# Projecting edge attributes inside the second attention pass, with GpSimd's key gathers moved twelve units earlier

## The chip, the cores and the metric

The program runs on one core of a Trainium2 chip, as one launch. Its time is the device time in microseconds (us) of that core. The engines have queues of their own and meet through semaphores: PE (TensorE, matmuls), DVE (VectorE), ACT (ScalarE), POOL (GpSimd) and SP (SyncE, which here only issues DMAs). "Full clock" is 2.4 GHz on TensorE, "half clock" 1.2 GHz; the profile writes the granted clock as 1.0 and 0.5.

## The reference

Four graph layers over one graph of 6250 nodes and 200000 edges sorted by destination, 96 features each, with a layer norm after each. Layers 1 and 3 are an average and two convolutions (sums over edges that depend on the two ends alone); layer 0 and layer 2 are attention passes. Layer 2 is the one that reads the edge attributes:

```python
def _L2_gnn_ref(x, edge_index, edge_attr, Wq, bq, Wk, bk, We, be, Wv, bv):
    ...
    Q_h = (x @ Wq + bq).reshape(N, H, D)
    K_h = (x @ Wk + bk).reshape(N, H, D)
    V_h = (x @ Wv + bv).reshape(N, H, D)
    E = (edge_attr @ We + be).reshape(-1, H, D)
    ...
    score = src * dest / jnp.sqrt(jnp.asarray(D, x.dtype))
    score = score * E
    score = jnp.exp(jnp.clip(score.sum(-1, keepdims=True), -5.0, 5.0))
    msg = V_h[src_idx] * score
    wV = jax.ops.segment_sum(msg, dst_idx, num_segments=N)
    Z = jax.ops.segment_sum(score, dst_idx, num_segments=N)
    h_out = wV / (Z + 1e-06)
```

## The kernel before

Edges stand in tiles of 128, one edge per partition. The tiles are laid out as 1616 steps; a *group* is 4 steps, a *body* 4 groups (16 steps), and each of the two attention passes runs 101 bodies. The order of the work on every engine is written out by hand in that engine's function, with semaphore waits; nothing is scheduled by a tool.

The stages, in order of time:

1. Set-up, and the projection of layer 0 into a table in DRAM (`table[0]`, rows of 400 bytes).
2. DVE sorts keys of all edges (`sort_keys`, with PE transposes) and makes tables of steps (`list_tables`).
3. The **building loop**: 280 *chunks* (70 bodies of `RING` = 4). For a chunk DVE makes 16 pairs of one-hot matrices with two instructions (`build_hot`, L1502), PE multiplies them (L803, 16 bf16 matmuls), ACT copies four banks to bf16 (L980) and SP stores the chunk in `alist` (L467). In the first 264 chunks the loop also projects edge attributes, 6 tiles a chunk: SP loads them (L462), PE transposes them (`turn_attributes`, L747), DVE copies the transposes out (L1513), PE multiplies by `we` (`project_attributes`, L756), ACT copies the result (L986) and SP stores it in `eproj` (L472).
4. **Pass 0**, the attention of layer 0 (`body0`).
5. Norms, a pass over the built lists (L868, L884), two projections.
6. **Pass 2**, the attention of layer 2 (`body2`). POOL gathers the rows of `table[1]` by source, one indirect DMA of 128 rows a step (L662), into four group buffers; it may fill a buffer for the next body when `msgs[q]` says that DVE has read it. SP loads a group's projected attributes from `eproj` (L570, here four DMAs of 48 KB). For each group DVE multiplies gathered keys by queries (L1736), multiplies by the attributes (L1741, from the SBUF tile `eattr`), reduces and clips the logits, makes the one-hot of a later group (L1093) and the messages (L1553); PE turns a one-hot (L712), sums messages (L738) and spreads queries to the edges of a group two groups ahead (L731).
7. Two more passes over the lists with their projections, and the last norm.

POOL also prepares pass 0. The rows that pass 0 needs are gathered by source from `table[0]` in 202 *units* of 8 steps (L652, two buffers `kept_rows`), and SP moves each full buffer to `fetch` in DRAM (`keep_unit`, L436). POOL may begin unit n when the store of unit n-2 has landed. Where in SP's queue the stores stand is fixed: 38 in the sort, then the three DMAs that store the sorted keys, 6 more, 2 ahead of the building loop, 60 in it (one after each body), and 96 in pass 0, one after each of its first 96 loads of a body. Body i of pass 0 needs units 2i and 2i+1. In POOL's own queue 35 gathers of sorted keys (`gather_step_keys`, L641) stand ahead of unit 44 (`KEYS_AFTER`). DVE waits for them before it can make the lists (L1475).

## Time and profile before

| | us |
|---|---|
| median of three runs (lowest, highest) | 7145.31 (7138.61, 7156.49) |
| the profiled execution | 7140.16 |
| its span | 7138.4 |
| first chunk of the building loop to the end of its last one-hot | 780.6 to 1851 |
| pass 0 | 1858 to 3029 |
| pass 2 | 3767 to 5857 |

| engine | busy, us | share of the span |
|---|---|---|
| PE | 5287.0 | 74% |
| DVE | 4679.5 | 66% |
| ACT | 2246.1 | 31% |
| POOL | 3556.4 | 50% |

The page cuts the span into 40 equal slices of 178 us; a digit is the busy share in tenths. The building loop lies in slices 5 to 11, pass 0 in 11 to 17, pass 2 in 22 to 33. A row of the timeline gives the start, the length, the engine and line, the operation, the tiles written and read, and, in brackets, how long the engine was idle before it and what ended that. A row of the groups of instructions gives the count, then busy us and mean ns of one, then the idle time before them and its releasers.

### The profile page before, as it was taken

What the parts mean: (1) busy time and instruction counts of PE and PEld (TensorE: products, weight loads), DVE (VectorE), ACT (ScalarE), POOL (GpSimd) and SP (SyncE); (2) the same over time, 40 slices, a digit from 0 to 9 for tenths busy, and PEclk for the clock granted to TensorE, in tenths of its full rate; (3) what the DMA queues carried; (4) which work ended last, traced back from release to release, by engine and by line L of the source; (5) the groups of instructions that cost most, each with busy time, mean ns of one, the idle gap of its engine ahead of it and who ended that gap; (6) DMA issues with size and microseconds to landing.
All of it is one profiled execution on the core that took longest, in us unless ns stands there. A gap on an engine that the chain in (4) does not pass through costs nothing.

```text
span 7138.4 us, 155243 instructions
## 1 busy us (share of the span) xinstructions
PE 5287.0 (74%) x41835; PEld 4566.6 (64%) x41836; DVE 4679.5 (66%) x13167; ACT 2246.1 (31%) x4238; POOL 3556.4 (50%) x3315
## 2 busy tenths in 40 slices
PE   1110588888899999849986666666666658998997
PEld 1110588888788888737765555555555546776776
DVE  5882688888999999963356565555555564334334
ACT  1000466667655555510013333333333322001000
POOL 4887765665377777400007777777777760000000
PEclk7555799999655555579985555555555557998998
DMA  4223899999655555448844444444444444885886
GB/s 70 57 64 77 214 333 333 335 332 334 190 142 144 143 142 144 119 130 267 267 156 115 115 114 114 114 114 114 113 113 114 114 108 158 267 267 185 267 267 209
DMA packets 1182448, 1244.83 MB, mean 174 GB/s; under 512 B 761685, under 2 KB 903669, under 8 KB 1182279
## 3 DMA queue, kind: packets, MB, share of 16 engines
q1 hardware_dynamic: 1051148, 998.28, 45.8%
q0 software_dynamic: 131232, 245.82, 14.6%
q8 instruction: 21, 0.34, 0.0%
q14 instruction: 47, 0.39, 0.0%
HBM read 925.59 MB, written 318.01 MB: 174 GB/s over the span
## 4 chain that ended last, share of the span: by engine, by line
POOL 29%; PE 29%; issue 14%; DVE 14%; DMA 6%; ACT 3%; DVEq 2%; SPq 2%; ACTq 0%; POOLq 0%
POOL gath L662 23%; PE ps L868 13%; PE ps L884 10%; POOL kept_rows L652 6%; DMA eattr<-in_edge_attr 6%; DVE acc L1114 4%; DVEq L371 2%; ACT tmp L980 2%; PE ps L747 1%; PE ps L691 1%; PE ps L756 1%; PE ps L803 1%; DVE logit L1578 1%; DVE logit L1591 1%; DVE dvals L1573 1%
## 5 line engine op out<-in xcount | busy, mean ns | idle before, releaser
L652 POOL DMA_INDIRECT kept_rows<-table,src_s x1616 | 1876.1, 1161 | 909.3 <-issue 475.1
L662 POOL DMA_INDIRECT gath<-table,src_s x1616 | 1609.6, 996 | 548.1 <-issue 491.9
L738 PE MATMUL ps<-msg,onehot_f 128*128 128x101 f32 (+1 forms) x6464 | 1570.3, 420 | 65.9 <-DVE msg L1553 30.4
L738 PEld LDWEIGHTS ps<-msg,onehot_f 128*128 128x128 f32 x6464 | 1373.1, 314 | 222.7 <-DVE msg L1553 222.7
L712 PE MATMUL ps<-ident_bf,onehot 128*128 128x128 bf16 x3232 | 465.5, 296 | 665.7 <-DVE onehot L1093 645.4
L868 PE MATMUL ps<-qp,tab 128*128 128x288 bf16 x6120 | 849.9, 287 | 141.5 <-DVEq L1085 141.3
L1638 DVE TENSOR_REDUCE msg<-ps 128x96 f32<-128x288 f32 x873 | 399.3, 457 | 818.6 <-PE ps L884 740.5
L969 ACT ACTIVATE onehot_f<-onehot 128x512 f32<-128x512 bf16 x808 | 881.1, 1091 | 0.0
L1114 DVE TENSOR_TENSOR acc<-acc,ps 128x101 f32 (+1 forms) x3232 | 826.6, 256 | 39.3
L868 PEld LDWEIGHTS ps<-qp,tab 128*128 128x128 bf16 x6120 | 599.3, 98 | 296.2 <-issue 142.0
L973 ACT ACTIVATE msg<-logit 128x16 f32<-128x16 f32 (+1 forms) x808 | 179.8, 222 | 1922.2 <-DVE logit L1750 1424.9
L1736 DVE TENSOR_TENSOR tab<-gath,ps 128x384 f32<-128x384 f32 x404 | 223.9, 554 | 852.1 <-DMA gath<-table,src_s 846.2
L712 PEld LDWEIGHTS ps<-ident_bf,onehot 128*128 128x128 bf16 x3232 | 268.9, 126 | 749.7 <-DVE onehot L1093 727.2
L980 ACT ACTIVATE tmp<-ps 128x512 bf16<-128x512 f32 x1120 | 577.7, 604 | 300.7 <-PE ps L803 290.8
L884 PE MATMUL ps<-qp,tab 128*128 x4608 | 661.6, 287 | 0.0
L884 PEld LDWEIGHTS ps<-qp,tab 128*128 128x128 bf16 x4608 | 451.4, 98 | 115.8
L963 ACT ACTIVATE onehot_t<-ps 128x512 bf16<-128x512 bf16 x808 | 500.9, 620 | 9.9 <-PE ps L712 9.9
L731 PE MATMUL ps<-qp,onehot_t 128*128 x4848 | 483.1, 279 | 1.5 <-ACT onehot_t L963 1.5
L731 PEld LDWEIGHTS ps<-qp,onehot_t 128*128 128x128 bf16 x4848 | 464.3, 144 | 18.1 <-issue 2.1
L1553 DVE TENSOR_TENSOR msg<-gath,msg 128x384 f32<-128x384 f32 x808 | 445.6, 551 | 3.4 <-ACT msg L973 3.4
L756 PE MATMUL ps<-we,tab 97*128 97x96 f32 x3168 | 427.5, 287 | 4.1 <-DVE tab L1513 0.9
L756 PEld LDWEIGHTS ps<-we,tab 97*128 97x128 f32 x3168 | 395.8, 201 | 15.5 <-DVE tab L1513 13.4
(270 smaller groups left out, 6598.7 us busy)
## 6 DMA issues: line engine op xcount, KB each, us to landing
tab<-alist SPq DMA_DIRECT2D x612, 320.0 KB
tab<-alist SPq DMA_DIRECT2D x576, 256.0 KB
alist<-tmp SPq DMA_DIRECT2D x280, 512.0 KB
fetch<-kept_rows SPq DMA_DIRECT2D x202, 400.0 KB, 3.1
gath<-fetch SPq DMA_DIRECT2D x404, 200.0 KB
eattr<-eproj SPq DMA_DIRECT2D x1616, 48.0 KB
eattr<-in_edge_attr SPq DMA_DIRECT2D x264, 288.0 KB
eproj<-tab SPq DMA_DIRECT2D x264, 288.0 KB
```

The lines of the kernel that those rows point to most:

```text
L652: pool.indirect_dma_start(kept_rows[:, n % 2, t, :], None, table[0], bass.IndirectOffsetOnAxis(ap=src_s[:, s:s + 1], axis=0)).then_inc(gat ...
L662: pool.indirect_dma_start(gath[:, q * GROUP + j, 0:2 * D], None, table[1], bass.IndirectOffsetOnAxis(ap=src_s[:, s:s + 1], axis=0)).then_i ...
L712: m = nc.tensor.transpose(ps[:, 0, :].bitcast(BF16)[:, t * P:t * P + P], onehot[:, q, t // 2, :, t % 2], ident_bf[:, :])
L731: m = mm(ps[:, bank, t * width:(t + 1) * width], onehot_t[:, t, :], part[:, bass.ds(w[t], width)], start=(n == 0), stop=(n == len(qparts) ...
L738: m = mm(ps[:, 6 + q % 2, t * PITCH:t * PITCH + width], onehot_f[:, q, t, :], source(t), start=True, stop=True)
L756: m = mm(ps[:, 6 + h, t * D:(t + 1) * D], eattr_t[:, h * ET // 2 + t, :], we[:, :], start=True, stop=True)
L868: m = mm(ps[:, half, 0:3 * D].rearrange("p (n c) -> p n c", n=3), stream[u][:, hi - u * UNIT_PAIRS, :], qp[:, :, hi * PITCH:hi * PITCH + D ...
L884: m = mm(ps[:, 2 + u, 0:3 * D].rearrange("p (n c) -> p n c", n=3), stream[u][:, UNIT_PAIRS + t, :], qp[:, :, bass.ds(at[t], D)], start=(t ...
L963: nc.scalar.activation(onehot_t[:, :, :], ps[:, 0, :].bitcast(BF16)[:, 0:GROUP * P].rearrange("p (j e) -> p j e", j=GROUP), ACT.Copy).then ...
L969: nc.scalar.activation(onehot_f[:, q, :, :].rearrange("p (u h) d -> p u d h", h=2), onehot[:, q, :, :, :], ACT.Copy).then_inc(onehot_f_rea ...
L980: nc.scalar.activation(made[:, r, j * 4 * P:(j + 1) * 4 * P], ps[:, j, :], ACT.Copy).then_inc(bank_free[j], 1)
L1114: a = v.tensor_tensor(acc[:, bass.ds(w[t], width)], acc[:, bass.ds(w[t], width)], ps[:, 6 + q % 2, t * PITCH:t * PITCH + width], ALU.add)
```

## The change

The projection leaves the building loop and stands in pass 2. There, for each group of 4 tiles, SP loads the raw attributes where it loaded the projected ones; PE turns them (4 f32 transposes into bank 1), ACT copies the transposes out, PE multiplies them by `we` (into bank 4 or 5), and DVE reads the product there, in PSUM. `eproj`, its stores and its 264 block loads are gone. SP's stores of kept units stand elsewhere: 28 in the sort, 4 after the key stores, 2 ahead of the building loop, 46 in it (two after every three bodies), and 122 in pass 0 (five after every four bodies, and two at its end). POOL's key gathers stand ahead of unit 32. DVE, at the head of pass 2, waits for the stores of `table[1]` and sets a row of ones (the bias row) in `eattr_t`.

```diff
-ET = 6
-E_BODIES = -(-REACHED // (ET * RING))
-KEPT_SORT, KEPT_KEYS, KEPT_LISTS, KEPT_BUILD = 38, 6, 2, 60
+KEPT_SORT, KEPT_KEYS, KEPT_LISTS = 28, 4, 2
+KEPT_BUILD = LBODIES // 3 * 2
...
@@ SP: the building loop
-            def serve_body(i):
+            def store_body(i):
                 for r in range(RING):
-                    n = sp.snap(i * RING + r)
-                    sp.wait_ge(bank_full[5], n + 1)
-                    load_attributes(r, n * ET + 2 * ET)
-                    store_chunk(r, n)
-                    store_projected(r, n)
+                    store_chunk(r, sp.snap(i * RING + r))
             with sp.Fori(0, KEPT_BUILD // 2, 1) as i:
-                for half in range(2):
-                    serve_body(sp.snap(i * 2 + half))
-                    keep_unit(sp.snap(i + (KEYS_AFTER + KEPT_LISTS) // 2), half)
+                for part in range(3):
+                    store_body(sp.snap(i * 3 + part))
+                    if part:
+                        keep_unit(sp.snap(i + (KEYS_AFTER + KEPT_LISTS) // 2), part - 1)
...
@@ SP: pass 0
-            with sp.Fori(0, pairs, 1) as k:
-                for half in range(2):
-                    load_body(sp.snap(k * 2 + (1 + half)))
-                    keep_unit(sp.snap(k + KEPT_AHEAD // 2), half)
+            rounds = (ITERS - 1) // 8
+            with sp.Fori(0, rounds, 1) as k:
+                unit = 0
+                for b in range(8):
+                    load_body(sp.snap(k * 8 + (b + 1)))
+                    for _ in range(2 if b % 4 == 3 else 1):
+                        keep_unit(sp.snap(k * 5 + (KEPT_AHEAD // 2 + unit // 2)), unit % 2)
+                        unit += 1
...
@@ SP: pass 2
-                    sp.wait_ge(link[q][1], k + ITERS)
+                    sp.wait_ge(e_turned, k * GROUPS + (q + 1 - GROUPS))
@@ PE
+            def turn_attributes(q, n, e16):
+                pe.wait_ge(eloaded[q], e16)
+                if not isinstance(n, int) or n:
+                    pe.wait_ge(e_copied, n)
+                for t in range(GROUP):
+                    m = nc.tensor.transpose(ps[0:D, 1, t * P:(t + 1) * P], eattr[:, q * GROUP + t, :], ident[:, :])
+                m.then_inc(e_turned, 1)
+            def project_attributes(q, n, read):
+                pe.wait_ge(e_copied, n + 1)
+                if read is not None:
+                    pe.wait_ge(link[(q + 2) % GROUPS][1], read)
+                for t in range(GROUP):
+                    m = mm(ps[:, 4 + q % 2, t * D:(t + 1) * D], eattr_t[:, q % 2, t, :], we[:, :], start=True, stop=True)
+                m.then_inc(e_projected, 1)
...
@@ ACT: pass 2, slot2
                     copy_turned(c, i + n)
+                    copy_attributes(c, (i - ITERS + n) * GROUPS + c if isinstance(i, int) else act.snap((i - ITERS + n) * GROUPS + c))
@@ DVE
             await_act("q2_1")
+            dve.wait_ge(s_table, TABLE_STORED[1])
+            chain(v.memset(eattr_t[D:D + 1, :, :, :], 1.0))
...
-                    v.tensor_tensor(prod[:, :, :], prod[:, :, :], eattr[:, q * GROUP:(q + 1) * GROUP, :], ALU.mult).then_inc(link[q][1], 1)
+                    v.tensor_tensor(prod[:, :, :], prod[:, :, :], ps[:, 4 + q % 2, 0:GROUP * D].rearrange("p (j c) -> p j c", j=GROUP), ALU.mult).then_inc(link[q][1], 1)
```

On PE, one group's work in the loop of pass 2 stands so before; L712 turns the one-hot of group 2, L738 sums group 0, L731 spreads queries for group 2 (the first of its twelve):

```order
L712 MATMUL ps<-ident_bf,onehot 128x128 [waits onehot_ready2]
L712 MATMUL ps<-ident_bf,onehot 128x128 x3
L738 MATMUL ps<-msg,onehot_f 128x104 [waits onehot_f_ready0,msgs0]
L738 MATMUL ps<-msg,onehot_f 128x104 x3
L371 ISA
L371 TENSOR_LOAD rows
L731 ISA [waits turned_sb2]
L731 MATMUL ps<-qp,onehot_t 128x96
```

And so in the change, where the lines are L689, L715 and L708, and the new ones L725 and L734:

```order
L689 MATMUL ps<-ident_bf,onehot 128x128 [waits onehot_ready2]
L689 MATMUL ps<-ident_bf,onehot 128x128 x3
...
L725 MATMUL ps<-ident,eattr 96x128 [waits e_copied]
L725 MATMUL ps<-ident,eattr 96x128 x3
L715 MATMUL ps<-msg,onehot_f 128x104 [waits onehot_f_ready0,msgs0]
L715 MATMUL ps<-msg,onehot_f 128x104 x3
...
L734 MATMUL ps<-we,tab 128x96 [waits link0_1,e_copied]
L734 MATMUL ps<-we,tab 128x96 x3
```

The attributes' transposes stand between the turned one-hot and the sums, their projection between the sums and the spread; both are of the group two ahead.

On SP, the queue ahead of the building loop and its first chunk, before (`fetch<-kept_rows` is the store of a unit, `key_dram` the sorted keys, `lrow` tables of lists, `alist` a chunk):

```order
L436 DMA fetch<-kept_rows 128x2x400 x38
L443 DMA key_dram<-qp 128x13x128
L444 DMA key_dram<-qp 128x13x1
L446 DMA key_dram<-qp 1x1
L436 DMA fetch<-kept_rows 128x2x400 x6
L452 DMA lrow_dram<-onehot_f 128x15x1 x2
...
L462 DMA eattr<-in_edge_attr 128x6x96 x2
L436 DMA fetch<-kept_rows 128x2x400 x2
```

and in the change:

```order
L431 DMA fetch<-kept_rows 128x2x400 x28
L438 DMA key_dram<-qp 128x13x128
L439 DMA key_dram<-qp 128x13x1
L441 DMA key_dram<-qp 1x1
L431 DMA fetch<-kept_rows 128x2x400 x4
L447 DMA lrow_dram<-onehot_f 128x15x1 x2
...
L431 DMA fetch<-kept_rows 128x2x400 x2
```

The key stores are behind 28 unit stores, not 38, and no attribute load stands ahead of the loop.

On POOL, the change has the key gathers behind 256 kept gathers (32 units of 8); before, they were behind 352 (44 units):

```order
L629 DMA kept_rows<-table,src_s 128x100 x256
L618 DMA tab<-key_dram,onehot_f 128x129 x35
L629 DMA kept_rows<-table,src_s 128x100 x1360
```

So 96 kept gathers, twelve units, have gone from ahead of the key gathers to behind them.

## Rows read from the trace of the kernel before

**Rows 1.** The page: busy tenths in 40 slices, granted clock, DMA share.

```profile
PE   1110588888899999849986666666666658998997
...
DVE  5882688888999999963356565555555564334334
...
POOL 4887765665377777400007777777777760000000
PEclk7555799999655555579985555555555557998998
```

**Rows 2.** Busy time by stage: building loop, its last chunks, pass 0, pass 2.

```profile
core 0: us, PE busy (x) PEld busy (x) DVE busy (x) ACT busy (x) POOL busy (x), PEclk, DMA share, GB/s
780.60:1815.00 1034.40, 886.49 (x8945) 840.54 (x8946) 874.48 (x1056) 711.75 (x1578) 621.07 (x493) 0.93 1.06 330
1821.00:1851.00 30.00, 18.54 (x212) 15.15 (x210) 29.88 (x27) 27.99 (x56) 0.00 (x0) 0.83 0.61 249
1858.00:3029.00 1171.00, 1078.94 (x8081) 977.54 (x8078) 1104.30 (x5262) 665.20 (x1214) 769.57 (x752) 0.56 0.51 137
3767.00:5857.00 2090.00, 1424.37 (x9680) 1222.08 (x9680) 1240.14 (x4015) 667.62 (x1211) 1599.28 (x1612) 0.53 0.44 114
```

**Rows 3.** POOL, groups of instructions: sort to unit 32, pass 0, pass 2.

```profile
L652 POOL DMA_INDIRECT kept_rows<-table,src_s x256 | 366.5, 1432 | 80.7 <-issue 80.7
...
L652 POOL DMA_INDIRECT kept_rows<-table,src_s x744 | 760.2, 1022 | 310.1 <-issue 210.6 <-DMA fetch<-kept_rows 99.5
...
L662 POOL DMA_INDIRECT gath<-table,src_s x1573 | 1562.3, 993 | 479.1 <-issue 479.1
```

**Rows 4.** Timeline around the key gathers: POOL, then DVE.

```profile
575.36 0.94 POOL L652 DMA_INDIRECT kept_rows<-table,src_s  x1 [0.30 <-issue]
...
697.70 0.94 POOL L641 DMA_INDIRECT tab<-key_dram,onehot_f  x1 [0.30 <-issue]
...
740.14 0.95 POOL L641 DMA_INDIRECT tab<-key_dram,onehot_f  x1 [0.30 <-issue]
...
580.84 0.18 DVE L1472 TENSOR_SCALAR onehot_f<-onehot_f 128x35 int32<-128x35 f32 x1
742.99 0.17 DVE L1475 TENSOR_SCALAR onehot_f<-tab 128x15 int32<-128x15 int32 x1 [161.96 <-DMA tab<-key_dram,onehot_f]
```

**Rows 5.** Timeline of DVE in the building loop's last chunks, which carry no attributes.

```profile
1834.90 1.22 DVE L1502 TENSOR_TENSOR onehot_f<-iota,tab 128x2048 bf16<-128x2048 bf16 x1
1836.04 1.21 DVE L1502 TENSOR_TENSOR gath<-iota,tab 128x2048 bf16<-128x2048 bf16 x1
1837.17 1.22 DVE L1502 TENSOR_TENSOR onehot_f<-iota,tab 128x2048 bf16<-128x2048 bf16 x1
```

**Rows 6.** Timeline inside the loop, with attributes: POOL, then DVE.

```profile
1318.32 0.94 POOL L652 DMA_INDIRECT kept_rows<-table,src_s  x1 [0.30 <-issue]
...
1321.84 1.93 POOL L652 DMA_INDIRECT kept_rows<-table,src_s  x1 [0.30 <-issue]
...
1325.32 2.78 POOL L652 DMA_INDIRECT kept_rows<-table,src_s  x1 [0.30 <-issue]
...
1321.72 1.23 DVE L1502 TENSOR_TENSOR onehot_f<-iota,tab 128x2048 bf16<-128x2048 bf16 x1
1324.93 1.21 DVE L1502 TENSOR_TENSOR onehot_f<-iota,tab 128x2048 bf16<-128x2048 bf16 x1
1326.07 1.22 DVE L1502 TENSOR_TENSOR gath<-iota,tab 128x2048 bf16<-128x2048 bf16 x1
```

**Rows 7.** Timeline of one group in pass 2: POOL, DVE, PE.

```profile
4603.17 1.09 POOL L662 DMA_INDIRECT gath<-table,src_s  x1 [0.30 <-issue]
...
4602.88 0.56 DVE L1741 TENSOR_TENSOR tab<-tab,eattr 128x384 f32<-128x384 f32 x1
...
4604.73 0.61 PE L712 MATMUL ps<-ident_bf,onehot 128*128 128x128 bf16 x4 [1.51 <-DVE onehot L1093]
4605.36 2.04 PE L738 MATMUL ps<-msg,onehot_f 128*128 128x104 f32 x8
4607.19 1.17 PE L731 MATMUL ps<-qp,onehot_t 128*128 x12
```

**Rows 8.** PE at half clock after pass 2: f32 transposes and matmuls of a projection.

```profile
5901.26 1.73 PE L680 MATMUL ps<-ident,gath 128*96 128x128 f32 x7 [34.12 <-ACT gath L943]
5903.03 3.31 PE L691 MATMUL ps<-w3a,gath 96*128 96x96 f32 x14
5906.13 1.70 PE L680 MATMUL ps<-ident,gath 128*96 128x128 f32 x7
...
5903.00:5933.00 30.00, 29.72 (x130) 0.50 0.00 0
```

**Rows 9.** PE alone in stretches of the sort: busy, granted clock, DMA share, GB/s.

```profile
233.80:236.80 3.00, 3.00 (x13) 0.50 0.17 34
...
236.90:240.30 3.40, 0.00 (x0) 0.99 0.19 34
```

More of the change, by code:

```diff
@@ L521, in _ @@
                 load_rows(q, 0)
[L522 to L527 removed]
+            rounds = (ITERS - 1) // 8
[6 more added lines that the diff above has]
+                        unit += 1
+            for i in range(rounds * 8 + 1, ITERS):
                 load_body(i)
+                for n in range(KEPT_AHEAD + rounds * 10 + (i - rounds * 8 - 1), KEPT if i == ITERS - 1 else KEPT_AHEAD + rounds * 10 + (i - rounds * 8)):
+                    if n < KEPT:
+                        keep_unit(n, n % 2)
             def load_unit(u, w, more):
@@ L823, in _ @@
                 pe.wait_ge(s_lcols[k], len(LTURNS) // 2)
-            for a, b, attributes in ((0, E_BODIES, True), (E_BODIES, LBODIES, False)):
-                with pe.Fori(a, b, 1) as i:
-                    for r in range(RING):
-                        build_chunk(r, i, attributes)
+            with pe.Fori(0, LBODIES, 1) as i:
+                for r in range(RING):
+                    build_chunk(r, i)
             pe.wait_ge(s_wrap, 64)
@@ L906, in slot2 @@
                 c = (q + 2) % GROUPS
+                keep = (lambda x: x) if isinstance(i, int) else pe.snap
+                group = keep((i - ITERS + n) * GROUPS + c)
                 if not (last and q >= 2):
                     turn(c, i + n, i + n)
+                    turn_attributes(c, group, keep((i - ITERS + n + 1) * (16 * GROUP)))
                 pe.wait_ge(msgs[q], i + 1)
@@ L911, in slot2 @@
                 if not (last and q >= 2):
+                    project_attributes(c, group, i + 1)
                     spread_rows(c, i + n, now + n * BODY + c * GROUP)
@@ L980, in copy_chunk, with copy_attributes @@
                     nc.scalar.activation(made[:, r, j * 4 * P:(j + 1) * 4 * P], ps[:, j, :], ACT.Copy).then_inc(bank_free[j], 1)
-                if attributes:
-                    act.wait_ge(e_stored[r % 2], act.snap(i * 32 + (r // 2 * 16 + 16)))
-                    n2 = act.snap(n1 + 1)
-                    for h in range(2):
-                        act.wait_ge(bank_full[6 + h], n2)
-                        nc.scalar.activation(eout[:, r % 2, h * ET // 2:(h + 1) * ET // 2, :], ps[:, 6 + h, 0:ET // 2 * D].rearrange(
-                            "p (j c) -> p j c", j=ET // 2), ACT.Copy).then_inc(bank_free[6 + h], 1)
+            def copy_attributes(q, n):
+                act.wait_ge(e_turned, n + 1)
+                if not isinstance(n, int) or n > 1:
+                    act.wait_ge(e_projected, n - 1)
+                nc.scalar.activation(eattr_t[0:D, q % 2, :, :], ps[0:D, 1, :].rearrange("p (j e) -> p j e", j=GROUP),
+                                     ACT.Copy).then_inc(e_copied, 1)
             project(0)
@@ L998, in _ @@
                                          ACT.Copy).then_inc(s_lcols[1], 1)
-            for a, b, attributes in ((0, E_BODIES, True), (E_BODIES, LBODIES, False)):
-                with act.Fori(a, b, 1) as i:
-                    i16 = act.snap(i * 16 + 16)
-                    for r in range(RING):
-                        copy_chunk(r, i, i16, attributes)
+            with act.Fori(0, LBODIES, 1) as i:
+                i16 = act.snap(i * 16 + 16)
+                for r in range(RING):
+                    copy_chunk(r, i, i16)
             def slot0(q, i, last=False):
@@ L1531, in _ @@
                 build_hot(r, r * CH)
-            for a, b, attributes in ((0, E_BODIES, True), (E_BODIES, LBODIES - 1, False)):
-                with dve.Fori(a, b, 1) as i:
-                    for r in range(RING):
-                        build_chunk(r, i, attributes)
+            with dve.Fori(0, LBODIES - 1, 1) as i:
+                for r in range(RING):
+                    build_chunk(r, i)
             for r in range(RING):
-                build_chunk(r, LBODIES - 1, False, last=True)
-            for r in range(2):
-                dve.wait_ge(e_stored[r], 32 * E_BODIES + 16)
+                build_chunk(r, LBODIES - 1, last=True)
             for r in range(RING):
```

86 lines of the change are left out of this document (19 added, 67 removed).

## The prediction

> **What bounds the kernel now.** I read the page's slices first, then the busy time by stage, then the rows around each place that the diff touches. No engine is full over the whole span; each stage has a bound of its own [rows 1].
>
> In the building loop the DMA engines are full (share 1.06 at 330 GB/s), DVE works 874 of 1034 us [rows 2]. A chunk takes 1034.4 / 264 = 3.92 us there. The last chunks carry no attributes: DVE issues a one-hot instruction every 1.135 us (1834.90 to 1837.17 for two), so a chunk is 2.27 us, with DVE busy 29.88 of 30 us and a DMA share of 0.61 [rows 2, 5].
>
> In pass 0 DVE is busy 94% and PE 92%, at half clock mostly (0.56) [rows 2]. POOL is nearly a bound as well: 93 units (x744) take 760.2 + 310.1 = 1070.3 us, 11.51 each, one a body. Of that only 99.5 / 93 = 1.07 us is waiting for a store; the unit itself needs 8 x 1.326 = 10.6 us [rows 3].
>
> In pass 2 POOL is the bound: it waits for nothing but its own 0.30 us of issue, and 16 x (0.993 + 0.304) = 20.75 us is the body [rows 3]. PE is idle 1.51 us of each group of 5.19 us [rows 7].
>
> Ahead of the loop DVE stands still for 161.96 us, until 742.99, for the key gathers. They began at 697.70, directly behind a kept gather: POOL was late, not the keys [rows 4].
>
> **The change part by part.** The sum is made against the profiled execution, 7140.2 us, which is 5 us under the median.
>
> *Key gathers.* 256 kept gathers end at 575.3, so unit 32 began at 575.4; DVE had its step numbers at 581.0 [rows 3, 4]. POOL now comes to the key gathers at about 577: SP holds the store of unit 28 until the sort is over and the keys are stored, which delays unit 30 by an estimated 2 us (three more DMAs to issue). They start at 581, not 697.7, and DVE goes on 116.7 us earlier. SP stores the keys as soon as the sort is over, before DVE has its step numbers, so nothing else is late. **-117 us**; if POOL were later by a whole unit, some 12 us, -105.
>
> *Building loop.* Of each of 264 chunks go six transposes, twelve matmuls, two copies on DVE, two on ACT, one load and one store of 288 KB. On DVE, PE, ACT and SP alone the loop would be 280 x 2.27 = 636 us. But POOL must still bring 46 units in it, 368 gathers, and SP stands at their stores. Here the gathers meet DVE. A gather lasts 0.94 us when DVE does nothing of note. The one at 1321.84, issued 0.12 us into a one-hot instruction, ended 0.82 us behind that instruction's end; the one at 1325.32, issued 0.39 us into one, ended 0.81 us behind the end of the next [rows 6]. Against one-hot instructions without a break, a gather that is let in at one end finishes 0.82 us later, the next is issued 0.30 us later, 0.07 us into the second instruction, and gets in at that one's end: one gather in two instructions, 2.27 us. While DVE works its 636 us, POOL makes 636 / 2.27 = 280 gathers; the other 88 take 1.25 us each, in 110 us for which SP waits at a store and DVE soon has no room. So the loop is 746 us. Before it was 1070 us (780.6 to 1851). **-324 us**. Bounds: 636 us if gathers get in more easily (-434); if each misses one end more (3.41 us), 187 are made in the 636 us and 181 x 1.25 = 226 us are left, 862 us (-208). I take the middle, since 0.07 us is nearer to the 0.12 of the row than to the 0.39.
>
> *Pass 0.* Twenty-six units more are left for it. Five units in four bodies are 5 x 10.6 = 53.0 us against 4 x 11.51 = 46.0: POOL becomes the bound, 24 times 7.0 us, +168; up to two units are in hand when it begins, some 16 us. **+152 us**. Bounds: 8 x 1.25 = 10.0 us a unit throughout, less 21 us in hand, gives +75; if a whole unit stands beside four bodies each time, 24 x 10.6 = +254.
>
> *Pass 2.* The new wait and memset at its head cost DVE about 1 us (an estimate), and the first groups some 3 us each on PE; POOL has 16 gathers (21 us) to make meanwhile, which covers both. In the loop each group adds on PE 4 transposes and 8 f32 matmul instructions (4 tiles). At half clock seven transposes take 1.77 us and fourteen matmuls 3.10 us [rows 8], so these are 1.01 and 1.77 us, 2.78 us against 1.51 us of idle time. The group on PE would be 0.63 + 1.83 [rows 7] + 0.97 (the spread, estimated as its 1.17 less 0.20 of drain) + 2.78 = 6.2 us, over POOL's 5.19. At full clock the same group would be about half of that, and POOL stays the bound. So this term hangs on the clock. In the building loop, where PE had transposes, f32 and bf16 matmuls in turn, 0.93 was granted [rows 2]. Against that, the projection behind pass 2 kept PE busy 29.72 of 30 us on f32 transposes and matmuls, at 0.50 all the time [rows 8]. The new group mixes both with bf16 work. I take it that the clock goes up and down, often enough: while PE is behind it has no idle time, and it needs the full clock only about a third of the time to keep 5.19 us. ACT was busy 668 of 2090 us [rows 2]; its added copy, an estimated 0.6 us for each of 404 groups, makes that 910. The loads have the sizes that they had. **0 us**, bounds -78 and +412 (1.02 us x 404 groups).
>
> The bound below nothing is this: a gather in each group is held by DVE's L1741, which reads two SBUF tiles. It ends at 4603.44, the gather issued at 4603.17 at 4604.26, 0.82 us later [rows 7]. In the change that instruction reads PSUM. If the held time (0.993 - 0.945 us, x 1616) is given back, that is -78. I count nothing for it, since the groups then draw closer and the one-hot of L1093 comes in the way of the next gather.
>
> Sum: -117 - 324 + 152 + 0 = -289, 6851 us for the profiled execution, **6856** beside the median.
>
> What a page says of the last term stands apart. By the Trainium skill, "SBUF — State Buffer", section "Who interferes with whom", a DVE instruction with two SBUF inputs contends with a GpSimd instruction that reads SBUF, and one with at most one SBUF input, outside the two-port modes, does not. By that rule L1741 leaves the gathers alone from now on, which is the rival of 6778 us below; the row agrees with its first half.
>
> **Rivals.** (a) *Pass 2 is bound by PE at half clock*, slower than before. For it speak the 30 us at 0.50 [rows 8] and the 0.56 of pass 0, where PE was busy 92% [rows 2]. Price: up to 1.02 x 404 = 412 us, 7268 us; with the full clock a little too rare, half of that, 7062. It decides when PE's mean group passes 5.19 us, and the whole ends above the kernel before only from 5.91 us (289 / 404 = 0.72 us more), so only if nearly all of the pass is at half clock. Against it: in the sort PE does only f32 transposes; 13 of them took 3.00 us, and the clock was 0.99 in the 3.4 us behind them [rows 9]. Chance 16%, half of it above the old time.
>
> The Trainium skill, "TensorE: Matmul & The Clock Gate", section "Part 4: PE-mode transpose", says that transposes do not count as busy for the clock. By that rule the transposes added would not help the clock up, and (a) is likelier; the clock in the sort speaks against the rule.
>
> (b) *The loop is not held by POOL*: gathers get in whenever, 636 us, so 6746. The gathers of 1.9 and 2.8 us speak against it. 10%.
>
> (c) *Pass 2's gathers are freed*: 6856 - 78 = 6778. 13%.
>
> (d) *SP's double stores stand in series*. SP cannot issue the loads of the next body while it waits for two units in a row; then pass 0 gets +254, not +152: 6958. For it speaks that SP's queue is strictly in order; against it, that in three of four bodies POOL gets ahead and the second unit is partly there. 11%.
>
> **How the numbers follow.** The forecast has 50%, its own range 6790 to 6930. The rivals have 16, 10, 13 and 11. A measurement of this kernel can tell 0.3% from no change, 7124 to 7167. Slower: half of (a), 8%. Within: 2%, the middle of (a). Faster: 90%. For the range I leave out the upper half of (a), and below, what (b) and (c) would make together: **6720 to 7070**.
>
> **What the profile of the changed kernel would show.** DVE's wait for the keys ends at about 626 us. The loop lasts 750 us; POOL has hardly an idle moment in it but for issue, its gathers there last about 1.97 us where one-hots run without a break, and SP waits at the unit stores. Pass 0 takes about 1320 us, 13.2 us a body, POOL without waits for stores, DVE under 85% busy. Pass 2 takes 2090 us, PE over 85% busy or at a clock well above 0.53, POOL idle for issue alone. I am wrong if pass 2 grows with POOL waiting for DVE's messages and the clock at 0.5; if the loop lasts as long as DVE's 636 us; or if pass 0 keeps its 11.5 us a body.

## The result, and the profile after

| | before | after |
|---|---|---|
| median, us | 7149.92 (7138.61 to 7156.49, 4 runs) | 6816.73 (6801.28 to 6819.62, 4 runs) |
| ratio | | 0.9535, 95% interval 0.9522 to 0.9548 |
| profiled execution, span | 7138.4 | 6816.8 |
| mean granted clock of PE | 0.711 | 0.788 |

The changed kernel was measured once more with the last batch of experiments: 6831.13 us (6830.27 to 6841.48, 4 runs), ratio 0.9566 (0.955 to 0.9582). The two profiled executions differ by 22.9 us in their spans, 21.8 of it in the building loop, by one event that comes with the experiments. That the 14 us between the two medians come from it too is likely and not shown, since only the profiled execution has a trace.

The spans differ by 321.6 us. Taken apart at the first and last instructions of each stage in the two timelines:

| stretch | before | after | difference | predicted |
|---|---|---|---|---|
| start to DVE's first step behind the key gathers | 742.99 | 630.22 | -112.8 | -117 |
| from there to the first one-hot of the loop | 37.6 | 36.9 | -0.7 | 0 |
| building loop | 1070.3 | 726.4 | -343.9 | -324 |
| to the first group of pass 0 | 9.5 | 15.4 | +5.9 | 0 |
| pass 0, first to last group | 1158.6 | 1338.2 | +179.6 | +152 |
| to the first group of pass 2 | 752.0 | 761.9 | +9.9 | 0 |
| pass 2, first to last group | 2091.1 | 2028.5 | -62.6 | 0 |
| to the end | 1276.4 | 1279.2 | +2.8 | 0 |

The page after, against [rows 1]: busy tenths in 40 slices, granted clock, and the chain that ended last.

```profile
PE   2111556678878777399978888888888869998997
...
DVE  5886888878888788733366666666666663334334
...
POOL 3887888867777777000047777777777730000000
PEclk7555776755555555699979989899999969998998
...
POOL 46%; PE 27%; issue 14%; DVE 10%; SPq 1%; DMA 1%; ACT 1%; DVEq 0%; POOLq 0%; ACTq 0%
POOL gath L639 23%; POOL kept_rows L629 23%; PE ps L840 14%; PE ps L856 10%; DVE qp L1343 2%; DVE qp L1344 2%; PE ps L668 2%; PE ps L741 1%; PE ps L657 1%; POOL tab L618 0%; SPq L389 0%; DVE tab L1639 0%; DVE tmp L1137 0%; DVE node L1141 0%; DVE node L1134 0%
```

POOL works in every stage in which it has gathers, and its two lines of gathers are 46% of the chain. The clock of pass 2, fives in its slices before, is mostly eights and nines.

Busy time by stage after, against [rows 2]: building loop, pass 0, pass 2.

```profile
core 0: us, PE busy (x) PEld busy (x) DVE busy (x) ACT busy (x) POOL busy (x), PEclk, DMA share, GB/s
690.00:1390.00 700.00, 422.57 (x4298) 352.59 (x4299) 611.26 (x537) 548.48 (x1074) 588.65 (x351) 0.71 0.70 253
1405.00:2707.00 1302.00, 1037.64 (x7805) 941.02 (x7805) 1056.25 (x5062) 641.59 (x1172) 976.90 (x959) 0.56 0.50 137
3445.00:5480.00 2035.00, 1669.50 (x14311) 1477.38 (x14311) 1249.70 (x4025) 880.77 (x1602) 1509.75 (x1574) 0.91 0.46 117
```

In the loop the DMA share has gone from 1.06 to 0.70, and DVE works 611 of 700 us. In pass 0 DVE is down from 94% to 81%; POOL is busy 977 us, and with 0.30 us of issue for each of 959 gathers (288 us) it has no more than 37 of 1302 us left. In pass 2 PE works 245 us more than in [rows 2], in 55 us less, and is still idle 18% of the time.

The key gathers after, against [rows 4]: timeline of POOL, then of DVE.

```profile
581.05 1.64 POOL L629 DMA_INDIRECT kept_rows<-table,src_s  x1 [0.30 <-issue]
584.95 0.94 POOL L618 DMA_INDIRECT tab<-key_dram,onehot_f  x1 [2.26 <-DVEq L1066]
```
```profile
583.95 0.18 DVE L1453 TENSOR_SCALAR onehot_f<-onehot_f 128x35 int32<-128x35 f32 x1
630.22 0.17 DVE L1456 TENSOR_SCALAR onehot_f<-tab 128x15 int32<-128x15 int32 x1 [46.09 <-DMA tab<-key_dram,onehot_f]
```

POOL now waits for DVE's step numbers, 2.26 us, and DVE for the gathers 46.09 us and not 161.96. The step numbers themselves came at 583.95, 3 us later than before. Of the 4 us short of the prediction these are 3; the rest is the 0.8 us from their end to the first key gather.

One-hots and gathers in the loop, against [rows 6]: timeline of POOL and DVE after.

```profile
859.92 1.22 DVE L1482 TENSOR_TENSOR onehot_f<-iota,tab 128x2048 bf16<-128x2048 bf16 x1
859.99 1.97 POOL L629 DMA_INDIRECT kept_rows<-table,src_s  x1 [0.30 <-issue]
...
861.05 1.22 DVE L1482 TENSOR_TENSOR gath<-iota,tab 128x2048 bf16<-128x2048 bf16 x1
862.19 1.22 DVE L1482 TENSOR_TENSOR onehot_f<-iota,tab 128x2048 bf16<-128x2048 bf16 x1
862.26 1.96 POOL L629 DMA_INDIRECT kept_rows<-table,src_s  x1 [0.30 <-issue]
```

That is the picture of the prediction to the hundredth: one gather in two instructions, issued 0.07 us into one of them, 2.27 us apart, 1.97 us long. Of the loop's 362 gathers 263 took about 2 us, 95 about 0.94 us and four 1.1 to 1.3. Together 263 x 2.27 + 99 x 1.25 = 721 us of 726. The stalls are SP's, here in 300 us of the loop:

```profile
SPq L431 <- DMA kept_rows<-table,src_s: 110.5, 18, 13.9
```

GpSimd's gathers, against [rows 3]: the group in pass 0, then, from the page, the one of pass 2.

```profile
L629 POOL DMA_INDIRECT kept_rows<-table,src_s x965 | 983.5, 1019 | 327.2 <-issue 309.7 <-DMA fetch<-kept_rows 17.6
```
```profile
L639 POOL DMA_INDIRECT gath<-table,src_s x1616 | 1549.9, 959 | 551.9 <-issue 492.1
```

The wait for stores in pass 0 fell from 99.5 to 17.6 us. In pass 2 a gather takes 959 ns where it took 993.

### The profile page after: what moved, and what is told of

Its sections match the earlier page's. It is cut to its first block, busy times and chain, and to the rows that moved or that the text cites. A ratio compares the mean times of both kernels' runs of the same rounds, so it can differ in the third digit from the quotient of the medians.

```text
span 6816.8 us, 154026 instructions
## 1 busy us (share of the span) xinstructions
PE 5081.3 (75%) x41931; PEld 4357.1 (64%) x41932; DVE 4404.3 (65%) x12639; ACT 2281.9 (33%) x4114; POOL 3621.2 (53%) x3315
## 4 chain that ended last, share of the span: by engine, by line
POOL 46%; PE 27%; issue 14%; DVE 10%; SPq 1%; DMA 1%; ACT 1%; DVEq 0%; POOLq 0%; ACTq 0%
POOL gath L639 23%; POOL kept_rows L629 23%; PE ps L840 14%; PE ps L856 10%; DVE qp L1343 2%; DVE qp L1344 2%; PE ps L668 2%; PE ps L741 1%; PE ps L657 1%; POOL tab L618 0%; SPq L389 0%; DVE tab L1639 0%; DVE tmp L1137 0%; DVE node L1141 0%; DVE node L1134 0%
## 5 line engine op out<-in xcount | busy, mean ns | idle before, releaser
L629 POOL DMA_INDIRECT kept_rows<-table,src_s x1616 | 2000.5, 1238 | 541.3 <-issue 513.2
L639 POOL DMA_INDIRECT gath<-table,src_s x1616 | 1549.9, 959 | 551.9 <-issue 492.1
L715 PE MATMUL ps<-msg,onehot_f 128*128 128x101 f32 (+1 forms) x6464 | 1295.0, 364 | 42.1 <-DVE msg L1523 20.7
L715 PEld LDWEIGHTS ps<-msg,onehot_f 128*128 128x128 f32 x6464 | 1152.6, 268 | 112.6 <-DVE msg L1523 95.3
L689 PE MATMUL ps<-ident_bf,onehot 128*128 128x128 bf16 x3232 | 401.1, 263 | 508.3 <-DVE onehot L1074 486.2
L778 PE MATMUL ps<-gath,onehot_f 128*128 128x128 bf16 x4480 | 440.7, 270 | 289.7 <-DVE gath L1482 186.4
L778 PEld LDWEIGHTS ps<-gath,onehot_f 128*128 128x128 bf16 x4480 | 368.1, 122 | 362.2 <-DVE gath L1482 242.0
L689 PEld LDWEIGHTS ps<-ident_bf,onehot 128*128 128x128 bf16 x3232 | 232.4, 113 | 563.1 <-DVE onehot L1074 538.5
L941 ACT ACTIVATE onehot_t<-ps 128x512 bf16<-128x512 bf16 x808 | 502.2, 621 | 21.8 <-PE ps L689 21.7
L734 PE MATMUL ps<-we,tab 97*128 97x96 f32 x3232 | 479.8, 295 | 21.5 <-ACT tab L965 1.4
L734 PEld LDWEIGHTS ps<-we,tab 97*128 97x128 f32 x3232 | 429.4, 207 | 73.7 <-ACT tab L965 73.3
L708 PE MATMUL ps<-qp,onehot_t 128*128 x4848 | 450.1, 210 | 0.0
```

The source lines that it names most:

```text
L629: pool.indirect_dma_start(kept_rows[:, n % 2, t, :], None, table[0], bass.IndirectOffsetOnAxis(ap=src_s[:, s:s + 1], axis=0)).then_inc(gat ...
L639: pool.indirect_dma_start(gath[:, q * GROUP + j, 0:2 * D], None, table[1], bass.IndirectOffsetOnAxis(ap=src_s[:, s:s + 1], axis=0)).then_i ...
L689: m = nc.tensor.transpose(ps[:, 0, :].bitcast(BF16)[:, t * P:t * P + P], onehot[:, q, t // 2, :, t % 2], ident_bf[:, :])
L715: m = mm(ps[:, 6 + q % 2, t * PITCH:t * PITCH + width], onehot_f[:, q, t, :], source(t), start=True, stop=True)
L734: m = mm(ps[:, 4 + q % 2, t * D:(t + 1) * D], eattr_t[:, q % 2, t, :], we[:, :], start=True, stop=True)
L778: m = mm(ps[:, j, t * P:(t + 1) * P], hot_lo[:, r % 2, u, :, h], hot_d[:, r % 2, u, :, h], start=True, stop=True)
```

## The experiments

The kernel before took 7146.47 us (median) beside the first four kernels below (the halves, the twelve units, the quarter), 7134.09 beside the four on pass 2's operand and clock, and 7142.43 beside the other four. Stage times are read as in the table above.

**The two halves of the change, each alone.** The kernel before with the units' new counts (in its loop they stand after each of the first 46 bodies, not two in three), and the changed kernel with the old ones:

```diff
-KEPT_SORT, KEPT_KEYS, KEPT_LISTS, KEPT_BUILD = 38, 6, 2, 60
+KEPT_SORT, KEPT_KEYS, KEPT_LISTS, KEPT_BUILD = 28, 4, 2, 46
...
+                    for _ in range(2 if b % 4 == 3 else 1):
+                        keep_unit(...)
```

> The kernel before, with one part of the change: the units of rows stand as in the changed kernel (28, 4, 2 and 46; keys at unit 32; five unit stores per four bodies in pass 0). The attributes are still projected in the building loop and stored. My theory (the key gathers come 113 us earlier; the building loop is held by its transfers and by DVE, not by the units, so 14 units fewer buy nothing there; pass 0 is held by GpSimd's gathers, so 24 units more cost about 180 us; pass 2 is untouched): keys -113, loop 0 (1070 us), pass 0 +180, pass 2 0, so 7150 + 67 = about 7215 us. Rival A (the units of rows are what holds the loop of the kernel before as well): the loop gives 14 units x 8 gathers x 1.26 us = 141 us back, about 7075 us. Rival B (pass 0's 180 us in the changed kernel come from something else than the units): about 7035 us.

Measured: 7183.72 us, ratio 1.0052 (1.0035 to 1.0068): slower by 37 us. The keys gave 114, the loop 31.5 (1070.3 to 1038.8), pass 0 took 180, pass 2 nothing. The loop was not quite indifferent: with units a body takes 15.8 us, the bodies behind the last unit 13.6, so a unit cost 2.2 us there, and 14 fewer gave 31.

> The changed kernel with the old placing of the units (38, 6, 2 and 60; keys at unit 44; one unit store per body in pass 0): the move of the attributes alone. My theory (the changed loop goes at the pace of GpSimd's gathers: 726 us for 362 of them, 2.0 us each with their pauses): keys +113 us against the changed kernel; 480 gathers in the loop, which is 120 more at 1.25 to 2.0 us, +150 to +240; pass 0 -180 (back to 11.5 us a body); pass 2 stays at 20.1 us a body. Sum +83 to +173, 6900 to 6990 us. Rival (the gathers don't hold the loop): loop 636 to 726 us, so 6817 + 113 - 180 - (0 to 90) = 6660 to 6750 us, faster than the changed kernel.

Measured: 6894.57 us, ratio 0.9649 (0.9633 to 0.9665), 5 us under the range of the theory. The loop took 870.8 us, where the prediction's own way of counting, 636 + (480 - 280) x 1.25, gives 886; pass 0 went back to 1157.1 us, pass 2 stayed at 2025.8. So the attributes' move makes the gain, 252 us, and the units' move alone is a loss; together they give 311 to 333, some 100 more than the sum of the two, -252 + 37. The reason is the price of 14 units in the loop: 31 us while the transfers hold it, 870.8 - 726.4 = 144 us once they don't. The second is a matter of spread as well as of number. With a unit in every body a body of this loop takes 13.05 us (the median), where one without a wait takes 9.08: some 4 us a unit. In the changed kernel, with two units in three bodies, it is some 4 us for the two.

**Twelve units from the loop back to before the keys.**

```diff
-KEPT_SORT, KEPT_KEYS, KEPT_LISTS = 28, 4, 2
-KEPT_BUILD = LBODIES // 3 * 2
+KEPT_SORT, KEPT_KEYS, KEPT_LISTS = 38, 6, 2
+KEPT_BUILD = 34
```

> The changed kernel with 12 units taken out of the building loop and put back ahead of the key gathers (38, 6, 2 and 34; keys at unit 44), pass 0 as in the changed kernel. My theory (the 12 units cost GpSimd the same wherever they stand, and each of the two places is held by it): keys +113 us, loop -(96 gathers x up to 1.7 to 2.0 us) but not below its 636 us floor, so -80 to -90; sum +23 to +33, 6840 to 6850 us. Rival A (the loop isn't held by the gathers): loop 0, 6930 us. Rival B (moving the keys was worth nothing by itself, since something else holds DVE after them): 6727 to 6737 us.

Measured: 6919.44 us, ratio 0.9676 (0.966 to 0.9692). My theory fell, rival A's 6930 was nearer: 88 to 103 us slower than the changed kernel, not 23 to 33. The keys cost 120 us (DVE goes on at 750.27), but the loop took 723.6 us with 34 units where it took 726.4 with 46. Ahead of the keys a unit costs about 10 us; in the loop, at two in three bodies, it seems to cost next to nothing (some 2 us each, as the changed kernel measured again shows below).

**A quarter of the gathers, and none.**

```diff
-                for t in range(2 * GROUP):
+                for t in range(2):
```

> The changed kernel with only two of the eight row gathers of each unit; the other rows stay zero, so the sums of the first pass lack most of their rows. Every store of a unit keeps its size and its place. It takes the gathers' cost away and leaves the stores. My theory (gathers hold the loop and pass 0): loop 726 -> 636 to 660 us, pass 0 1338 -> 1158 to 1170 us, keys and pass 2 as they were, about 6817 - 75 - 175 = 6570 us. Rival (the unit stores, not the gathers, cost the time in pass 0, two of 393 KB in some bodies): pass 0 stays at 1338 us, with single bodies longer, about 6740 us.

Measured: 6665.95 us in one run. Pass 0 did as the theory said: 1153.8 us. The loop did the opposite: 759.7 us, longer with 89 gathers than with 362. POOL's group in the loop, then the timeline of POOL and DVE at one of these gathers:

```profile
L631 POOL DMA_INDIRECT kept_rows<-table,src_s x89 | 509.5, 5725 | 257.6 <-DMA fetch<-kept_rows 240.9 <-issue 16.8
```
```profile
1025.00 37.23 POOL L631 DMA_INDIRECT kept_rows<-table,src_s  x1 [11.60 <-DMA fetch<-kept_rows]
...
1060.18 1.22 DVE L1484 TENSOR_TENSOR gath<-iota,tab 128x2048 bf16<-128x2048 bf16 x1
1062.53 0.94 POOL L631 DMA_INDIRECT kept_rows<-table,src_s  x1 [0.30 <-issue]
```

One gather lasted 37 us. DVE ran one-hots back to back all that time; the last began at 1060.18 and ended at 1061.40, and the gather ended 0.82 us behind it. Eleven of the 89 gathers were held like this. Meanwhile SP stands at the unit's store, the chunk stores wait behind it, the ring of four chunks fills, and ACT, PE and DVE stop for some 11 us. Only then does the gather get in. Eleven stops of DVE of 10.9 to 11.4 us are 123 us, and the loop is 124 us longer than the 635.9 of the next kernel.

> The changed kernel without any of the eight gathers of a unit in GpSimd's queue (the key gathers and those of pass 2 stay); the unit stores stay, with zero rows, so the sums are wrong. With two of eight gathers the loop still took 760 us. My theory (not the number of gathers but each wait for one that VectorE's unbroken one-hots hold out costs the loop time, one gather was held out for 37 us): with none the loop falls to 636 us, pass 0 stays at about 1154 us, total about 6817 - 90 - 184 = 6540 us. Rival (the unit stores of 393 KB themselves, in one queue with the chunk stores, cost it): the loop stays at 726 to 760 us.

Measured: 6533.33 us in one run. The loop took 635.9 us and pass 0 1154.6. Busy time in the loop and in pass 0:

```profile
690.00:1290.00 600.00, 393.75 (x4228) 338.46 (x4229) 600.00 (x530) 545.57 (x1058) 0.00 (x0) 0.76 0.65 261
1320.00:2460.00 1140.00, 1053.33 (x7959) 956.37 (x7959) 1078.80 (x5171) 653.39 (x1194) 0.00 (x0) 0.57 0.37 115
```

DVE is busy 600.00 of 600 us. All 202 unit stores are still there, so the stores cost nothing; what lengthens the loop is waiting for gathers that DVE keeps out. It does not go by their number: the quarter run has as many units, thus as many of SP's waits, as the changed kernel. But its POOL stood idle for over 0.4 us ahead of 34 gathers of the loop, against 4 in the changed kernel, and only a gather behind such a wait was ever kept out for 37 us.

**The changed kernel again.**

> The changed kernel once more, unaltered, beside the next three. The three profiles of the last batch had a building loop of 744 to 746 us, where the first profile of the changed kernel had 726, with the same code in that stage. If that is the chip or the hour, it shows here too: some 6830 us and a loop of about 745 us, and the others are to be held against this one. If not: 6817 us, loop 726.

Measured: 6831.13 us, ratio 0.9566 (0.955 to 0.9582), loop 748.2 us. The difference to the first profile is one gather:

```profile
695.17 37.00 POOL L629 DMA_INDIRECT kept_rows<-table,src_s  x1 [5.01 <-DMA fetch<-kept_rows]
732.48 0.95 POOL L629 DMA_INDIRECT kept_rows<-table,src_s  x1 [0.31 <-issue]
```

Six profiles with the changed loop have exactly one such gather, always about 25 us into the loop: this one, the kernel with 34 units, and four below; where the loop has 46 units it took 741 to 748 us. The first profile of the changed kernel and the last kernel below have none, and 726.4 and 725.3 us. In each of the six one body of the loop takes 27.8 us in place of 9.1: one event is 18.7 us. Without it the loop with 34 units would be at about 705 us. (The unprofiled times of that kernel fit this, without showing it: 6928.87 beside the profiled 6931.98, then 6909.88 and 6910.02.) Both with the event, the 12 units are worth 748.2 - 723.6 = 24.6 us, 2 us each; with the keys, which come 117.8 us later (750.27 against 632.47), this makes 93 us, where the two profiled executions are 90.5 us apart and the medians 88. The 24.6 takes the longest of the five loops; with the shortest, 741, it is 17. All six held gathers, and the eleven of the quarter run, are the first behind a wait for a store; in these loops no gather issued 0.30 us behind the one before it took more than about 2 us. Why one first gather slips in (issued 0.23 us into a one-hot, in the first profile) and others don't (0.22 and 0.24 us) is open.

**The source of DVE's second factor in pass 2.**

```diff
-  v.tensor_tensor(prod[:, :, :], prod[:, :, :], ps[:, 4 + q % 2, 0:GROUP * D].rearrange(...), ALU.mult)
+  v.tensor_tensor(prod[:, :, :], prod[:, :, :], xres[:, 0:GROUP, :], ALU.mult)
```

> The changed kernel, in which VectorE's second multiplication of pass 2 takes its second factor from an SBUF tile of the same shape and not from the PSUM bank with the projected attributes; all else, the waits too, is left, so the messages of pass 2 are computed with the wrong factor. My theory (before the change, that multiplication read two SBUF operands and held GpSimd's gather back for as long as it ran; with an operand in PSUM it doesn't): pass 2 goes back from 20.13 to 20.75 us a body, +62 us, 6880 us. Rival (the 62 us came from something else: the granted clock of TensorE, 0.53 before and 0.91 after, or the longer contiguous loads of attributes): pass 2 stays at 20.13 us a body, 6817 us.

Measured: 6839.39 us, ratio 0.9583 (0.9567 to 0.9599); pass 2 20.16 us a body. My theory fell: against 6831 and 20.11 for the kernel measured again, the SBUF operand costs almost nothing here.

And the reverse in the kernel before, L1741 with `at_dst`, in PSUM, in place of `eattr`:

> The kernel before, in which VectorE's second multiplication of pass 2 takes its second factor from PSUM (the rows of the first factor once more) and not from the loaded attributes in SBUF; the attributes are loaded and waited for as before, and the messages of pass 2 are computed with the wrong factor. My theory: pass 2 goes from 20.76 to 20.13 us a body with TensorE's clock still at 0.53, 7150 - 62 = 7088 us. Rival (the clock or the other new work made the difference): 7150 us.

Measured: 7118.25 us, ratio 0.9971 (0.996 to 0.9983); pass 2 20.43 us a body, 33 us less, half of what the theory gave (16 of them show in the medians; in this profile other stretches are 3 to 7 us longer). Both runs become clear when each long gather is put to the instruction of DVE whose end lies 0.82 us ahead of the gather's end. In 2000 us of pass 2, of the gathers that took over 60 ns more than the shortest:

| kernel | body, us | gathers held by | how many | longer by, in sum |
|---|---|---|---|---|
| before | 20.76 | second multiplication | 357 | 74.0 us |
| before, factor in PSUM | 20.43 | one-hot L1093 | 277 | 41.1 us |
| after | 20.13 | one-hot L1074 | 119 | 11.1 us |
| after, factor in SBUF | 20.16 | second multiplication | 136 | 13.4 us |

The changed kernel measured again has 62 gathers held by the one-hot, for 6.0 us, so the last two rows are no further apart than two executions of one kernel.

In all four the shortest gather takes 942 ns and the pause is 0.305 us, so a body can't be under 16 x 1.247 = 19.95 us; the rest is held time. It follows from where DVE stands against the gathers. A gather is issued 1247 ns behind the one before and needs to get in 122 ns later (942 - 820), at 1369. Before, the second multiplication begins 1013 ns (the median) behind the start of a gather and ends at 1571: 202 ns too late, and 74.0 / 357 is 207. After, with the factor in SBUF, it begins at 863 and ends at 1421, 52 ns too late, so that a third of them count. With the factor in PSUM the one-hot is next: it ends at 1503 in the kernel before and at 1409 in the changed one. So the other half of the 62 us is that all of DVE's group has moved forward, its one-hot by 0.09 us (1503 to 1409). DVE waits for next to nothing but the landing of the group's last gather. The waits of DVE in 2000 us before and 1970 us after:

```profile
DVE tab L1736 <- DMA gath<-table,src_s: 812.9, 386, 2.4
```
```profile
DVE tab L1707 <- DMA gath<-table,src_s: 765.5, 390, 2.1
```

From the end of that gather to DVE's first multiplication it is 1912 ns before, 1874 before with the factor in PSUM and 1776 after (medians). Before, SP issued the attribute loads 3.5 to 5.3 us behind that gather's end, where the next group's last gather is under way; after, 0.5 to 2.8 us behind it.

**The loads back at their old moment.**

```diff
-                    sp.wait_ge(e_turned, k * GROUPS + (q + 1 - GROUPS))
+                    sp.wait_ge(link[q][1], k + ITERS)
```

> The changed kernel, in which SyncE's loads of a group's attributes in pass 2 wait for VectorE's second multiplication of that group, as before the change, and not for TensorE's transposes; so they are issued 3.5 to 5.3 us behind the group's last gather again, beside the next group's last gather, and not 0.5 to 2.8 us behind. My theory, formed after the multiplication's source turned out not to be the cause in the changed kernel: the last gather lands 1.91 us after its end with such loads beside it and 1.78 us without; that puts VectorE's instructions 0.14 us later against the next gathers, and the two-operand SBUF instruction (the one-hot) then holds one gather in most groups for some 0.1 us more. Pass 2 goes from 20.13 to 20.35 to 20.45 us a body, +20 to +30 us. Rival (the landing has nothing to do with these loads, but with the granted clock or TensorE's work): 20.13 us, 0 us.

Measured: 6858.34 us, ratio 0.9606 (0.959 to 0.9622), 27 us above the changed kernel in the same batch; pass 2 20.37 us a body, landing 1845 ns behind the gather's end, the one-hot holds 299 gathers for 38.5 us. DVE's waits, in the same stretch as the row above:

```profile
DVE tab L1707 <- DMA gath<-table,src_s: 781.2, 386, 2.3
```

33 us for the operand (in the kernel before) and 25 for the loads (2052.0 - 2026.5) make 58 of the 62.6. Pass 2 in a row of kernels, each with one thing more, is 2091.1 us before, 2058.2 with the factor in PSUM, 2052.0 with all of the change but the loads' moment, 2026.5 with that too. So everything else that the change brings, the granted clock of 0.91 included, is worth some 6 us, and the cause of these is open. The price of the operand holds for its place in this row: in the changed kernel it is 5 us.

**The clock of pass 2.** The changed kernel without the transposes, then without the projections:

```diff
-                for t in range(GROUP):
-                    m = nc.tensor.transpose(ps[0:D, 1, t * P:(t + 1) * P], eattr[:, q * GROUP + t, :], ident[:, :])
-                m.then_inc(e_turned, 1)
+                pe.sem_inc(e_turned, 1)
```
```diff
-                for t in range(GROUP):
-                    m = mm(ps[:, 4 + q % 2, t * D:(t + 1) * D], eattr_t[:, q % 2, t, :], we[:, :], start=True, stop=True)
-                m.then_inc(e_projected, 1)
+                pe.sem_inc(e_projected, 1)
```

> The changed kernel without TensorE's transposes of the attributes in pass 2 (their semaphore is still raised, the copies and the projections still run on what stands in the bank, so pass 2 computes with wrong attributes). It asks which added work raised the granted clock of pass 2 from 0.53 to 0.91, and whether the clock carries time. If the time of pass 2 is set by GpSimd's gathers it stays at 20.1 us a body whatever the clock does, 6817 us; if TensorE's added 1.7 us a body is felt, it gets shorter. Theory on the clock: the two together make TensorE busy enough, so the clock falls back to between 0.53 and 0.9.

> The changed kernel without the four projection matmuls of each group in pass 2 (their semaphore is still raised; VectorE multiplies with what stands in the bank). The transposes stay. Time by GpSimd's gathers: 20.1 us a body, 6817 us. If transposes count for the clock as the ones in the sort seemed to (clock 0.99 behind them), it stays above 0.8; if they don't, it falls to about 0.53, as before the change.

Measured: 6844.60 and 6810.29 us, one run each. The pass-2 stretch of both, same columns as above:

```profile
3445.00:5480.00 2035.00, 1743.61 (x12549) 1560.09 (x12548) 1243.89 (x3976) 862.41 (x1582) 1504.28 (x1551) 0.72 0.45 115
```
```profile
3445.00:5480.00 2035.00, 1599.61 (x11132) 1360.82 (x11132) 1257.42 (x4020) 892.91 (x1600) 1500.42 (x1571) 0.77 0.46 117
```

The clock went 0.53 with neither (the kernel before), 0.72 with the projections alone, 0.77 with the transposes alone, 0.91 with both; a body took 20.30 and 20.08 us in the two. The time doesn't follow the clock. Without transposes the loads go some 0.6 us earlier (the median is 1.11 us behind the gather's end, not 1.69), an eighth of them ahead of that end; the landing is at 1826 ns, and the one-hot holds 225 gathers for 31 us. That the loads' moment is the cause here too is argued, not shown by a run of its own.

**Units as late as they are needed.**

```diff
-                    for _ in range(2 if b % 4 == 3 else 1):
+                    while unit < (b + 1) * GAIN // LAP:
...
+            for i in range(laps * LAP + 1, ITERS):
+                while n < 2 * i + 2:
+                    keep_unit(n, n % 2)
+                    n += 1
```

> The changed kernel with another spread of the unit stores in pass 0: 13 in 12 bodies in place of 15 in 12, and the rest where the last bodies need them; all else as it is. My theory (pass 0 is held by GpSimd at 10.6 us a unit for 122 units = 1293 us, while in the changed kernel SyncE makes a body wait for units that it needs much later, 1338 us): pass 0 about 1300 to 1310 us, the whole 28 to 38 us below the changed kernel, 6780 to 6790 us. Rival (nothing is gained, since GpSimd already works without a pause): 6817 us.

Measured: 6821.98 us, ratio 0.9559 (0.9543 to 0.9575); pass 0 1337.0 us against 1336.9 and 1338.2. Here LAP is 24 and GAIN 26. My theory fell. Nearly all bodies took 11.3 to 12.2 us until body 84 (two took 17.7), and 20 to 25 us from there on. In the changed kernel three of four take about 11.4 us and the fourth 18 to 21. POOL in its pass 0:

```profile
L634 POOL DMA_INDIRECT kept_rows<-table,src_s x964 | 986.2, 1023 | 333.8 <-issue 305.1 <-DMA fetch<-kept_rows 28.7
```

It hardly waited for a store in either spread (28.7 us here, 17.6 in the changed kernel): 964 gathers are 986.2 + 333.8 = 1320 us, and this order of the stores did not change that. The 9 us between the medians are less than the one event of the loop, which this profile hadn't.

Of the kernels that leave nothing out, none is clearly faster than the changed one.

## Why the prediction was right, and where it wasn't

The forecast was 6856 us; 6817 and 6831 us were measured, in its own range. The sum holds errors of both signs: pass 2 came out 63 us and the loop 20 us shorter than forecast, pass 0 28 us longer, and 18 us between the stages were left out. That they largely cancel is luck; the first three are taken one by one below.

*Key gathers, -117, measured -113.* Right, by its own steps.

*Building loop, 746 us, measured 726 and 748.* The floor of 636 us is shown (635.9 without gathers), the period of 2.27 us and the 1.97 us of a gather too; rival (b) is out. The step that failed is that the gathers are made as if in one queue beside 636 us of work, 280 in it and 88 behind. By that 34 units would have cost nothing at all, and a quarter of the gathers neither; they cost some 69 us (705 - 636), and 124 us with the gathers that are held for 37. What happens is local: in three bodies, 27.2 us of DVE's work, POOL gets 12 gathers in, SP holds the rest of the loop up for the other four of two units, and three bodies take 31.2 us. So it is from body 43 on; ahead of it six bodies share one stop of 8.2 to 8.9 us. All stops together are 89 us, the 110 of the prediction less 21. The gather that is held for 37 us was in no step; it adds 18.7 us where it occurs and by chance fills the gap.

*Pass 0, +152, measured +180.* POOL is the bound, at 13.28 us a body, as forecast (53.1 us in four bodies, 53.0 predicted); rival (d) is out. The term was mis-sized: the 16 us of "units in hand" gave nothing, and the 100.75 bodies between the first and the last group are 25.2 times four, at 7.13 us, not 24 times 7.0, another 12 us.

*Pass 2, 0, measured -62.6.* This step failed. The prediction saw the gather that L1741 holds and the one-hot that would come in its way, and weighed the second too high. PSUM in place of SBUF gave half of it, as the kernel before with that operand alone shows. Most of the rest (25 us) came from the loads' new moment, which was taken as equal because their sizes are. By the Trainium skill, "SBUF — State Buffer", section "Who interferes with whom", a DVE instruction with at most one SBUF input, outside the two-port modes, does not contend with GpSimd. That was rival (c); the runs agree that the second multiplication holds none any more, and measure -33, not -78, for it. The changed kernel with an SBUF operand shows the limit of such a rule: the contention is there, yet costs 5 us, since the instruction ends 52 ns behind the moment at which the gather gets in.

*The clock of pass 2* was the largest risk, and went the good way: 0.91, POOL without a wait but issue. PE is idle 18% of it, so rival (a) never came near. The Trainium skill, "TensorE: Matmul & The Clock Gate", section "Part 4: PE-mode transpose", says that a transpose doesn't count as PE-busy in the same way. With the transposes alone pass 2 has 0.77 against 0.53 with neither, and with the projections alone 0.72 against 0.91 with both, so here the transposes raise the clock, as the rows of the sort had hinted.

*Left out:* some 18 us between the stages, of which 9.9 lie between pass 0 and pass 2. That stretch is 752 to 759 us in the three kernels with the old pass 2 and 754 to 763 in those with the new one, so it varies by most of the difference; the rest is open.

## What to carry to other kernels

Where one engine's gathers are fitted in beside another's unbroken instructions, price a unit of work place by place: here it cost 10 us ahead of the keys, 7 in pass 0 (180 us for 26 units), 2 us in the loop, and 10 again once the loop held one in every body. Two changes that are a gain and a loss apart (-252 and +37 us) can be worth more together than their sum, when the first moves the bound to the resource that the second relieves. An order of transfers that changes no size can still shift when a wait ends, and a few tenths of a microsecond decide whether two engines collide in every group.

## What the runs showed of the hardware that I had not expected

- A GpSimd gather can be kept out for as long as DVE runs two-operand bf16 instructions in SBUF back to back: 37.0 us over 32 of them, in 17 cases of 36.98 to 37.23 us, each ended 0.82 us behind the last one. A gather that follows another by 0.30 us gets in every 2.27 us beside the same instructions.
- The loop got longer, 759.7 against 726.4 us (741 to 748 with one held gather), with a quarter of the gathers, and took 635.9 with none.
- Four loads of 48 KB each (the page's count), issued 3.5 to 5.3 us behind a gather and not 0.5 to 2.8, moved its landing from 1.78 to 1.85 us behind its end, and in the kernel before it was at 1.91; that was worth 25 us in pass 2.
- TensorE's granted clock in pass 2 was 0.53 before; with the projections alone it was 0.72, with the transposes alone 0.77, with both 0.91.
